# A fused decoder layer: chunk loop written out, cross values transposed, small work moved to GpSimd

## What was changed

The chunk loop is written out on all engines. The cross values are computed transposed, with the softmax denominators broadcast by a second set of products, and ScalarE makes the reciprocal as exp(-ln(1 + sum)). The two gate tiles are added on GpSimd ahead of the second gate product. GpSimd makes the router's weights. The output norm is one power of b_ss / 64 + EPS * b_sum^2.

```diff
-            for c in range(2 * CPB):
-                step(at(c // CPB, c % CPB))
-            with eng.Fori(2, B) as b:
-                for c in range(CPB):
-                    step(at(b, c))
+            for s in range(NCH):
+                step(at(s // CPB, s % CPB))
...
+            def both_gates(n, c, b):        # GpSimd, ahead of send_rows
+                if c:
+                    if later(n, 1):
+                        pool.wait_ge(gates_mm, n)
+                    pool.wait_ge(g_ok, n + 1)
+                    pool.tensor_tensor(g_both[:, :], g_s[:, c % 2, :], g_s[:, 1 - c % 2, :], ALU.add).then_inc(both_g_ok, 1)
...
             def head_power(n, c, b):
-                power(n, b_ms, b_rms, ms_ok, rms_ok, bw_ok)
+                power(n, b_ms, b_w, ms_ok, bw_ok, bo_ok)
...                                        # GpSimd, send_rows
+                pool.wait_ge(re_ok, n + 1)
+                hold(0)
+                pool.tensor_scalar(r_den[:, :], r_e[:, :], 1.0, 1e-12, ALU.add, ALU.add).then_inc(send_step, 1)
+                pool.wait_ge(send_step, n * SEND_STEPS + 1)
+                pool.tensor_tensor(r_p[:, :], r_den[:, :], neg_one[:, :], ALU.pow).then_inc(send_step, 1)
+                pool.tensor_copy(r_xn[:, par, :, D:D + 1], ...)
+                pool.wait_ge(send_step, n * SEND_STEPS + 2)
+                pool.tensor_tensor(r_xn[:, par, 1, D + 1:ROW], r_p[:, :], r_e[:, :], ALU.mult)
+                pool.tensor_copy(r_xn[:, par, 0, D + 1:ROW], r_p[:, :]).then_inc(send_step, 1)
                 pool.wait_ge(slots_ok, n + 1)
-                hold(0)
+                pool.wait_ge(r_normed, n + 1)
+                pool.wait_ge(send_step, n * SEND_STEPS + SEND_STEPS)
+                hold(5)
...
-            def xo_columns(n, c, b):        # ScalarE
-                evacuate(n, xo_t[:, :, :], two(tile["xo_cols"][:, 0:D]), xot_mm, xy_mm, xot_ok)
+            def x_denominators(n, c, b):
+                act.wait_ge(av_mm, n + 1)
+                act.activation(x_ln[:, :, :], two(tile["values"][:, D:2 * D]), ACT.Ln, bias=1.0).then_inc(xln_ok, 1)
+                act.wait_ge(xln_ok, n + 1)
+                if later(n, 1):
+                    act.wait_ge(xot_ok, n)
+                act.activation(x_rec[:, :, :], x_ln[:, :, :], ACT.Exp, scale=-1.0).then_inc(xrec_ok, 1)
...                                        # VectorE
-                dve.reciprocal(b_rec[:, :], b_sum[:, :]).then_inc(brec_ok, 1)
+                dve.scalar_tensor_tensor(out=b_floor[:, :], in0=b_sum[:, :], scalar=EPS, in1=b_sum[:, :],
+                                         op0=ALU.mult, op1=ALU.mult).then_inc(floor_ok, 1)
...
-                dve.tensor_tensor(b_t1[:, :], b_ss[:, :], b_rec[:, :], ALU.mult).then_inc(rms_step, 1)
-                dve.tensor_tensor(b_t2[:, :], b_t1[:, :], b_rec[:, :], ALU.mult).then_inc(rms_step, 1)
-                dve.tensor_scalar(b_ms[:, :], b_t2[:, :], 1.0 / M, EPS, ALU.mult, ALU.add).then_inc(ms_ok, 1)
-                dve.tensor_tensor(b_w[:, :], b_rms[:, :], b_rec[:, :], ALU.mult).then_inc(bw_ok, 1)
+                dve.scalar_tensor_tensor(out=b_ms[:, :], in0=b_ss[:, :], scalar=1.0 / M, in1=b_floor[:, :],
+                                         op0=ALU.mult, op1=ALU.add).then_inc(ms_ok, 1)
...
-                dve.tensor_scalar(x_den ... 1.0, None, ALU.add).then_inc(xden_ok, 1)
-                dve.reciprocal(x_rec[:, :], x_den[:, :]).then_inc(xrec_ok, 1)
-                dve.tensor_tensor(x_o ... ALU.mult).then_inc(xo_ok, 1)
+                dve.tensor_tensor(xo_t[:, :, :], two(tile["values"][:, 0:D]), x_rec[:, :, :], ALU.mult).then_inc(xot_ok, 1)
...
-                dve.tensor_copy(r_xn[:, c % 2, :, D:D + 1], ...)
-                for k in range(2):
-                    dve.tensor_scalar(hot[:, k, :], expert_no[:, :], top_f[:, k:k + 1], None, ALU.is_equal)
+                dve.tensor_tensor(hot[:, :, :], ..., ALU.is_equal)
-                dve.tensor_scalar(base[:, :], top_f[:, :], float(CAP), None, ALU.mult).then_inc(route_step, 1)
-                dve.tensor_scalar(r_den[:, :], r_e[:, :], 1.0, 1e-12, ALU.add, ALU.add).then_inc(route_step, 1)
-                dve.reciprocal(r_p[:, :], r_den[:, :]).then_inc(route_step, 1)
-                dve.tensor_tensor(slot_f[:, :], pos[:, :], base[:, :], ALU.add).then_inc(route_step, 1)
-                dve.tensor_copy(r_xn[:, c % 2, 0, D + 1:ROW], r_p[:, :])
-                dve.tensor_tensor(r_xn[:, c % 2, 1, D + 1:ROW], r_p[:, :], r_e[:, :], ALU.mult)
+                dve.scalar_tensor_tensor(out=slot_f[:, :], in0=top_f[:, :], scalar=float(CAP), in1=pos[:, :],
+                                         op0=ALU.mult, op1=ALU.add).then_inc(route_step, 1)
...                                        # TensorE
-                now_last = [c % 2] if c == 0 else [c % 2, 1 - c % 2]
-                product(tile["gates"][:, D:2 * D], [(half[:, :], g_s[:, i, :]) for i in now_last]).then_inc(gates_mm, 1)
+                if c:
+                    pe.wait_ge(both_g_ok, b * (CPB - 1) + c)
+                product(tile["gates"][:, D:2 * D], [(half[:, :], g_both[:, :] if c else g_s[:, 0, :])]).then_inc(gates_mm, 1)
...
-                for j in range(PAIRS):
-                    last = product(tile["values"][:, j * VW:(j + 1) * VW], [(e_t[:, j, :], v_bd[:, j, :])])
+                weights = pair_wide[:, :, :].rearrange("p i d -> p (i d)")
+                for a, of in enumerate((lambda j: v_bd[:, j, :], lambda j: weights)):
+                    for j in range(PAIRS):
+                        k, strip = j // 4, slice(VW * (j % 4), VW * (j % 4 + 1))
+                        last = product(tile["values"][strip, a * D + k * P:a * D + (k + 1) * P], [(of(j), e_t[:, j, :])])
                 last.then_inc(av_mm, 1)
-
-            def xo_columns(n, c, b):
-                flip(tile["xo_cols"], halves(x_o[:, :, :].rearrange("p j n -> p (j n)")), xot_mm)
```

More of the change, by code:

```diff
@@ L50 @@
 PAIRS = XH // 2
-VW = 2 * XD + 2
+VW = 2 * XD
 XSCALE = 1.0 / 4.0
@@ L70 @@
 SPARE = B * T
-ROUTE_STEPS = 11
+ROUTE_STEPS = 7
+SEND_STEPS = 3
 PIECES = 6
@@ L92, in decoder_layer @@
         half = sb("half", [P, P])
-        neg_half = sb("neg_half", [P, 4])
-        idle_v, idle_g = sb("idle_v", [P, 1]), sb("idle_g", [P, 3])
+        neg_half, neg_one = sb("neg_half", [P, 4]), sb("neg_one", [P, 1])
+        idle_v, idle_g = sb("idle_v", [P, 1]), sb("idle_g", [P, 6])
         before_experts = ExitStack()
@@ L130, in decoder_layer @@
         pair_of = part1("pair_of", [P, 2])
+        pair_wide = part1("pair_wide", [P, 2, XD])
         slopes = part1("slopes", [P, XH])
@@ L156, in decoder_layer @@
         f_abs, f_e, f_l = (part1(t, [P, D]) for t in ("f_abs", "f_e", "f_l"))
-        g_s = part1("g_s", [P, 2, D])
+        g_s, g_both = part1("g_s", [P, 2, D]), part1("g_both", [P, D])
         one_less = part1("one_less", [P, D])
@@ L169, in decoder_layer @@
         lg, lg_d, b_e = (part1(t, [P, H, M]) for t in ("lg", "lg_d", "b_e"))
-        lg_m, b_sum, b_rec, b_ss, b_t1, b_t2, b_ms, b_rms, b_w = (
-            part1(t, [P, H]) for t in ("lg_m", "b_sum", "b_rec", "b_ss", "b_t1", "b_t2", "b_ms", "b_rms", "b_w"))
+        lg_m, b_sum, b_floor, b_ss, b_ms, b_w = (
+            part1(t, [P, H]) for t in ("lg_m", "b_sum", "b_floor", "b_ss", "b_ms", "b_w"))
         b_p = part1("b_p", [P, D])
@@ L186, in decoder_layer @@
         sc, ex = part1("sc", [P, XH, KL]), part1("ex", [P, XH, KL])
-        sc_m, x_den, x_rec = (part1(t, [P, XH]) for t in ("sc_m", "x_den", "x_rec"))
+        sc_m = part1("sc_m", [P, XH])
         e_t = part1("e_t", [P, PAIRS, P])
-        x_o = part1("x_o", [P, PAIRS, 2 * XD])
+        x_ln, x_rec = part1("x_ln", [P, KT, P]), part1("x_rec", [P, KT, P])
         xo_t = part1("xo_t", [P, KT, P])
@@ L203, in decoder_layer @@
         pos = part1("pos", [P, 2])
-        base = part1("base", [P, 2])
         slot_f, off_f = part1("slot_f", [P, 2]), part1("off_f", [P, 2])
@@ L224, in decoder_layer @@
             [("counts", 4), ("e_cols0", 2), ("read", 0)],
-            [("xo_cols", 3), ("qk", 0), ("scores0", 0), ("mix0", 0)],
+            [("qk", 0), ("scores0", 0), ("mix0", 0)],
             [("f_cols", 0), ("decay_cols", 0), ("scores1", 0), ("mix1", 0)],
@@ L246, in decoder_layer @@
         small_made, ctx_doubled, ctx_mm, v_made = sem("small_made"), sem("ctx_doubled"), sem("ctx_mm"), sem("v_made")
-        k_made = sem("k_made")
+        k_made, pair_made = sem("k_made"), sem("pair_made")
         x_landed = [sem(f"x_landed{i}") for i in range(4)]
@@ L259, in decoder_layer @@
             "gates_mm less_ok gates_ok s_ok decay_mm h_ok ks_mm ks_ok sums_mm z_ok scores_mm a_ok")
[L260 to L263, removed]
+        logits_mm, lg_ok, lgm_ok, lgd_ok, be_ok, bsum_ok, floor_ok, bp_ok, p_mm, p_ok, mix_mm, mix_ok = sems(
+            "logits_mm lg_ok lgm_ok lgd_ok be_ok bsum_ok floor_ok bp_ok p_mm p_ok mix_mm mix_ok")
```

(97 more changed lines are left out.)

14 lines of the change are left out of this document (2 added, 12 removed).

## The program it belongs to

```python
def slot_attention(x):          # 4 heads, 64 slots, recurrent over time
    f = log_sigmoid(x @ Wf) / 8;  s = 1 - exp(f)
    hk = hk * exp(f_t) + outer(k_t, s_t);  p = softmax(q_t * scale @ hk)
    hv = hv * exp(f_t) + outer(s_t, v_t);  o_t = p @ hv
    o = o * rsqrt(mean(o * o, -1) + 1e-5) * g_norm_w       # per head
    return o @ Wo

def cross_attention(x, ctx):    # 16 heads of 16
    e = exp(scores - max(scores))
    attn = e / (1 + sum(e))
    return (attn @ V) @ W_o.T

def experts(x):                 # top 2 of 8, at most 1280 rows for each expert
    top_v, top_i = top_k(x @ Wr, 2)
    expv = exp(top_v - max(top_v));  top_p = expv / (sum(expv) + 1e-12)
    ye = (silu(xe @ W1) * (xe @ W3)) @ W2
    return scatter_add(top_p * ye)

x = x + slot_attention(layernorm(x))
x = x + cross_attention(layernorm(x), ctx)
x = x + experts(layernorm(x))
```

## The kernel as it stood

| | |
|---|---|
| time, median of 3 runs | 1486.77 us |
| profiled execution: time / span | 1484.94 us / 1482.9 us |
| instructions | 32499 |
| PE busy | 1366.7 us (92%) |
| DVE busy | 951.4 us (64%) |
| ACT busy | 633.6 us (43%) |
| POOL busy | 346.0 us (23%) |
| 200 to 300 us (chunks): PE, DVE, ACT, POOL busy | 92.25, 79.22, 46.73, 25.45 us |
| 820 to 1000 us (experts): PE busy | 180.00 of 180 us |

### Profiler output for the unedited kernel

The page is one execution under the profiler, slowest core; times in us unless marked ns, Lnnn a source line. Parts: engine busy times, 40 slices in busy tenths (PEclk is TensorE's granted clock), DMA queues, the critical chain, the costliest instruction groups (busy, mean ns, idle before and its releaser), DMA issues. The chain is left out here.

```text
span 1482.9 us, 32499 instructions
## 1 busy us (share of the span) xinstructions
PE 1366.7 (92%) x10841; PEld 1214.5 (82%) x10841; DVE 951.4 (64%) x3162; ACT 633.6 (43%) x1596; POOL 346.0 (23%) x524
## 2 busy tenths in 40 slices
PE   6899999899999999999848999999999999999995
PEld 4677777777777767767628999999999999999995
DVE  5577888787887778778654556455554545555442
ACT  2444554454554444444324435344443434444331
POOL 3113232231231322222220222122211112121122
PEclk9999999999999999999858999999999999999998
DMA  3821210100100100000003242412424142231111
GB/s 92 232 80 32 96 52 18 31 30 17 31 31 16 31 26 20 31 30 13 22 28 115 40 116 33 115 30 52 104 33 116 30 114 39 68 82 30 30 23 22
DMA packets 67292, 79.67 MB, mean 54 GB/s; under 512 B 11090, under 2 KB 60723, under 8 KB 67154
## 3 DMA queue, kind: packets, MB, share of 16 engines
q1 hardware_dynamic: 52562, 59.09, 13.1%
q0 software_dynamic: 14592, 18.91, 7.7%
HBM read 44.04 MB, written 33.96 MB: 53 GB/s over the span
## 5 line engine op out<-in xcount | busy, mean ns | idle before, releaser
L862 ACT ACTIVATE h_a<-banks 128x256 f32<-128x256 f32 x320 | 122.5, 383 | 358.0 <-PE banks L1370 355.7
L1304 DVE TENSOR_TENSOR h_f<-banks,h_a 128x256 f32<-128x256 f32 x320 | 135.6, 424 | 158.9 <-ACT h_a L862 150.2
L506 POOL TENSOR_TENSOR idle_g<-half 128x1 f32<-128x1 f32 x144 | 29.3, 203 | 703.4 <-DVE y_s L1323 396.8
L1370 PE MATMUL banks<-xe_t_hi,w_even_hi 128*128 128x256 f32 x640 | 180.3, 282 | 0.1
L1370 PE MATMUL banks<-xe_t_hi,w_odd_hi 128*128 128x256 f32 x640 | 179.3, 280 | 0.0
L1370 PE MATMUL banks<-xe_t_lo,w_even_hi 128*128 128x256 f32 x640 | 178.4, 279 | 0.0
L1370 PE MATMUL banks<-xe_t_hi,w_even_lo 128*128 128x256 f32 x640 | 178.2, 279 | 0.0
L1370 PE MATMUL banks<-xe_t_lo,w_odd_hi 128*128 128x256 f32 x640 | 177.7, 278 | 0.0
L1370 PE MATMUL banks<-xe_t_hi,w_odd_lo 128*128 128x256 f32 x640 | 177.7, 278 | 0.0
L851 ACT ACTIVATE h_t_hi<-h_f 128x256 fp32r<-128x256 f32 x320 | 131.8, 412 | 32.0 <-DVE h_f L1304 31.8
L1311 DVE TENSOR_TENSOR h_t_lo<-h_f,h_t_hi 128x256 fp32r<-128x256 f32 x320 | 133.5, 417 | 6.1 <-ACT h_t_hi L851 5.3
(11 more groups left out here) (240 smaller groups left out, 3500.2 us busy)
## 6 DMA issues: line engine op xcount, KB each, us to landing
raw<-in_w SPq DMA_DIRECT2D x24, 1024.0 KB, 5.9
expert_rows<-empty SPq DMA_DIRECT2D x4, 2580.0 KB, 11.1
xe<-expert_rows SPq DMA_DIRECT2D x40, 258.0 KB, 2.8
xin<-in_x SPq DMA_DIRECT2D x32, 128.0 KB, 2.3
out_dram<-x SPq DMA_DIRECT2D x32, 128.0 KB, 1.9
out_dram<-y_s,token POOLq DMA_INDIRECT x80, 3.8
mask_i<-in_mask SPq DMA_DIRECT2D x32, 32.0 KB, 1.8
expert_rows<-r_xn,send POOLq DMA_INDIRECT x64, 3.1
```

The source lines that it names most:

```text
L506: return pool.tensor_tensor(idle_g[:, i:i + 1], half[:, 0:1], half[:, 0:1], ALU.add)
L862: act.activation(h_a[:, f % 2, :], bank[2 + f % 4][:, 0:GS], ACT.Silu).then_inc(silu_ok, 1)
L1304: dve.tensor_tensor(h_f[:, f % 2, :], bank[2 + f % 4][:, GS:2 * GS], h_a[:, f % 2, :], ALU.mult)\
L1370: last = pe.matmul(dst, lhs, rhs, start=(i == 0), stop=(i == len(pairs) - 1))
```

## Expected

The prediction took TensorE as busy almost all the time in the chunks. It summed 13 us for the loop, 19 us for 32 chunks at 0.6 us and 2 us in the drain to 34 us: 1453 us, range 1430 to 1484.

## Timing with the edit

The kernel needs nearly the same time, 0.42% less.

The changed kernel takes 1483.71 us (median of 20 runs, 1475.36 to 1491.53) against 1487.04 us for the kernel before (20 runs, 1482.12 to 1497.76). The ratio is 0.9958, with a 95% interval of 0.9938 to 0.9978: about 6 us faster. The forecast was 34 us.

A forecast was written before the change was run, and what follows sets the result against it.

The forecast's parts named there:

- The loop: Chunk loop: writing out the six turns, where VectorE sat idle up to 2.6 us, saves about 13 us.
- The TensorE terms: TensorE per chunk: x_o's transposes save 0.42 us, the second gate product 0.39 us, the cross values no change.
- the transposes of x_o: TensorE, each chunk: these transposes go, 8.4 us over 20 chunks, or 0.42 us per chunk.
- the gate product: TensorE: the second gate product loses one of two factors in three chunks of four, 0.39 us less per chunk.
- VectorE's relief: VectorE loses about twelve small operations, 2 us per chunk, removing TensorE's 0.5 us wait for a_s.
- The cross values: TensorE, per chunk: 32 instructions of 128 columns in 32-row strips take 1.9 us against 1.97, no change.
- What GpSimd costs: GpSimd's gate sum (0.6 us, mostly hidden) and router weights delay norm powers; with ScalarE's activation, half of 1.3 us lost.
- ScalarE's added activation: ScalarE, each chunk: one activation more, counted among the costs that eat half of the 1.3 us.
- The way to the other side: Cross values: strips not side by side, 3.6 us, GpSimd eating other gains: 38 us more, 1525 us; slower by over 0.5%: 0.11.

The follow-up runs named there:

- the last two experiments: The changed kernel with query products ahead of b_p's transposes, ratio 0.9842; the changed kernel with gates summed by TensorE again, ratio 0.9909.

## Afterwards

### Why the prediction was wrong

The time moved the forecast way, from 1487.0 to 1483.7 us (ratio 0.9958), but by 6 us instead of 34, on the edge of the stated range.

**The main cause.** The chunk stage is not bound by TensorE's sum of work, though TensorE is busy 92% of the time in the kernel before. It is bound by one chain through TensorE, ScalarE, VectorE and GpSimd, from one chunk's masked mix (bt_s) to the next one's. What the change took from TensorE mostly lay beside that chain and came back as waits: TensorE's wait for b_p, the softmax weights that it transposes ahead of the mix, grew from 0.12 to 0.70 us. Apart from the loop, the change shortened 20 chunk periods by 1.4 us in all (433.8 us, against 435.2 in the kernel before with the loop alone written out), where the prediction had 0.6 us per chunk, 12 us. Those 1.4 us are a gain of 0.2 to 0.4 us in three chunks of four, less 0.7 us in the fourth, where the work put on GpSimd makes the chain wait. Two experiments say it directly: with 0.44 us of TensorE work added in each chunk, ahead of that wait, 20 periods grew by only 0.9 us. With the query products moved into the wait and no work removed, they shrank by 8.5 us and the kernel took 1465.6 us.

**The loop: about right.** The prediction took 13 us for the six turns, though its own row, 11.9 us for five, gives 14. With the loop alone written out, 20 chunk periods that held five turns took 10.6 us less, and the kernel had a ratio of 0.9919 to the one before, 12 us. The five periods with a turn are 2.6 us shorter on average (2.3 in the median), and some of the others grew by about 0.2 us. The Trainium skill, "Runtime: NRT & Kernel Launch", section "Instruction fetch mechanics", says that a taken branch to a target outside the fetched window forces an instruction fetch before execution continues. The 2.5 us agree with such a stall, but no run here shows that it is the fetch.

**The TensorE terms: the failing step.** The prediction counted 0.42 us for the transposes of x_o (the cross output) and 0.39 for the gate product as time, each by its busy time, without asking whether the chain waits for it, and with VectorE's relief made them 1.3 us per chunk, of which it kept 0.6. The runs showed 0.07 us in place of 0.6.
- x_o's transposes ran while TensorE had to wait for f_xnt, the normed input transposed, anyway. The projections that need it start 4.41 us into the period before, and 4.47 after.
- The second gate product lost 0.43 us but now waits for GpSimd's sum, 0.73 us, where the first product covers 0.53. With the sum back on TensorE the product ends at the same time, 9.98 against 9.99 us.
- The cross values were forecast at 1.9 us, no change from 1.97; before they were 1.87, as their 39.3 us were those of 21 chunks and not of 20, and after the change their slot is 1.02 us. The four strips do run side by side: 32 instructions of 128 columns in 1.02 us, 0.032 each, where one full-width instruction of 128 columns is spaced 0.11 us. The term was mis-sized by 0.9 us in the kernel's favour, and it made no difference: 0.7 us stand as wait for b_p behind it. The Trainium skill, "TensorE: Matmul & The Clock Gate", section "Part 3: Packing small matmuls — row/col tiling", says that the output's place among the partitions, 32j to 32j+32, picks the column tile, and that such tiles run concurrently; the trace agrees, in float32.

**VectorE's relief: a third of a microsecond.** The prediction said that about 2 us less VectorE work would remove TensorE's wait for a_s, the masked scores, 0.5 us per chunk. The log gates g_s are ready 0.65 us sooner, but ScalarE, which takes its work in the program's order, is busy with the q and k gates until it comes to down, the first factor made from them. Before, it waited 0.26 us there; now it has no wait, so gates made still sooner would not bring it there earlier. In an ordinary chunk, before and after:

```profile
327.97 0.38 ACT L775 ACTIVATE down<-banks 128x256 f32<-128x256 f32 x1 [0.26 <-PE banks L1370]
```

```profile
335.92 0.36 ACT L799 ACTIVATE down<-banks 128x256 f32<-128x256 f32 x1
```

So down ends 0.2 to 0.3 us sooner and a_s begins 0.25 us sooner than in the kernel before, and 0.4 and 0.3 to 0.4 us sooner than with the loop alone written out. TensorE's wait for a_s fell from 11.3 to 7.4 us in 450 us, not to nothing. The changed kernel with the gate sum back on TensorE has 20 periods of 428.0 us, 0.36 us per chunk less than with the loop alone: about that much of the 1.3 us was there to gain.

**What GpSimd costs: seen, but in the wrong form.** The prediction named the later norm powers and let them eat half of 1.3 us in every chunk. They cost nothing in three chunks of four, and 0.7 to 1.1 us in the fourth, where GpSimd makes the keys' tile k_bd (1.22 us) ahead of the norm factor x_rstd and VectorE waits 1.75 us for it. With k_bd behind x_rstd the period of that chunk fell from 22.65 to 21.91 us, and with either the router's weights back on VectorE or the gate sum back on TensorE to 21.59 and 21.55 us. Those kernels took 1475.1, 1472.6 and 1475.5 us, ratios of 0.9899, 0.9890 and 0.9909 to the kernel before. ScalarE's added activation, which the prediction also named, did not delay the chain: p_t, the transposed weights, is ready 0.97 us behind b_p in both kernels.

**The way to the other side did not come.** It had the strips not run side by side, 3.6 us; they took 1.02.

**What the profiled pair adds, and what stays open.** From the 4th chunk's g_s to the last one's, the changed kernel's profiled execution is 12.2 us shorter (607.5 against 619.7), and from there to the first expert gate 1.6 us shorter. But its first chunks are 10.2 us longer, and the experts, with the same code, 7.6 us longer (675.2 against 667.6, from ScalarE's first activation of an expert to its last). Together that is the 4.2 us by which its span is longer. In the first chunks TensorE's granted clock is lower. The stretches from 40 us on, first of the kernel before, then of the changed one:

```profile
40.00:60.00 20.00, 15.96 (x112) 12.27 (x110) 10.24 (x33) 7.40 (x20) 2.06 (x5) 0.91 0.97 273
60.00:80.00 20.00, 17.73 (x135) 14.08 (x135) 12.42 (x36) 9.70 (x24) 2.70 (x5) 1.00 0.50 142
```

```profile
40.00:60.00 20.00, 14.81 (x67) 10.78 (x69) 7.75 (x24) 7.17 (x20) 4.07 (x7) 0.76 0.99 274
60.00:80.00 20.00, 17.62 (x84) 11.81 (x86) 8.72 (x23) 7.13 (x18) 3.21 (x6) 0.66 0.54 156
```

The granted clock is the third number from the end of a line; 0.66 is mostly the lower level of 1.2 GHz. TensorE has gaps of 5.12, 1.78 and 2.07 us at 34 to 57 us there, which the kernel before has nearly alike (4.83, 1.10, 2.07 us). Over all eight profiles the loss goes with the clock and not with the change: where the mean granted clock from 30 to 80 us is 0.90 to 0.93 (the kernel before, and the changed one with the denominators' products twice, the gate sum on TensorE, the router's weights on VectorE, or the query products ahead), the fourth chunk's bt_s starts at 98.9 to 99.9 us. Where it is 0.83, 0.80 and 0.73 (the loop alone, k_bd behind x_rstd, the changed kernel), it starts at 104.5, 105.0 and 109.0 us. It also differs from run to run of one kernel: the mean granted clock of the changed kernel's 20 runs goes from 0.965 to 0.975, the three runs at 0.966 or less took 1488.6 to 1491.5 us and the six at 0.974 or more took 1475.4 to 1480.3. The profiled execution is the one at 0.965. The median of the 20 is 0.972, and the kernel before had 0.969 in the 13 runs beside the last two experiments, so this loss does not explain why the gain is small.

The experts are another matter. Their stretch took 667.6 us in the profile of the kernel before and 662.9 with the loop alone, at a granted clock of 1.00, and 672 to 675 us in all six kernels with the whole change or nearly all of it. These 5 to 8 us over the kernel before are as large as the whole measured gain, and about what is missing between the chunk periods (12 us shorter over 20 of the 31) and the 6 us by which the kernel became faster. With one profile for each kernel this is a hint. No run shows what in the change lengthens the experts, whose code is the same.

### What to carry to other kernels

Before removing work from an engine that is 90% busy, follow one period of the stage from a recurring instruction back to itself, through the order in which every engine takes its work. Work counts only where that chain waits for it, and a wait just behind a piece of work on the same engine says that removing the piece will mostly lengthen the wait. The first thing to try is the order: moving 1.1 us of products into a 0.7 us wait gained 0.4 us per chunk, while the 0.68 us removed in front of it came back as 0.59 us of wait. Small work given to an idle engine joins its queue: look at what the busy engine waits for behind it, in the chunk with the most work, not on average.

### What the runs showed of the hardware

- Four column strips of 32 ran concurrently in float32: 32 ns per instruction of 128 columns, where full-width ones of 128 columns are spaced 110 ns.
- A turn of a hardware loop across the engines cost about 2.5 us: VectorE sat idle 2.4 us at each, with no semaphore or DMA in the profile to wait for, and the periods with a turn were 2.6 us longer on average than with the loop written out.
- GpSimd's power took 0.56 us for 128x1 and 1.02 us for 128x4. A sum of 128x256 took it 0.73 us, where VectorE's operations of that size took 0.42.
- The same expert code ran with TensorE instructions of 256 columns spaced 113 ns in some stretches and 118 ns in others, at a granted clock of 1.00. Eight gate steps then take 16.79 or 17.41 us. No run shows why.
